# Convolution bands stored with four channels interleaved, read by TensorE with a step of four

## What was changed

The taps lie in memory in 64 sets of four channels, with the four channels of one position side by side. A row of four bands is then one run of 512 values instead of four runs of 128. The buffers take this order over, so the moving operand of a matmul takes every fourth value of a partition's run. The matmuls, their number, order and waits stay as they are.

```diff
-        self.W = sb("c_w", [128, self.S, 16, 128])
-        self.W2 = sb("c_w2", [32, self.S, 16, 32])
+        self.W = sb("c_w", [128, self.S, 4, 128, 4])
+        self.W2 = sb("c_w2", [32, self.S, 4, 32, 4])
...
-        sp.e.dma_start(self.W[:, i, :, :], bass.AP(self.taps.tensor, 16 * g * L, [[1, 128], [L, 16], [1, 128]])
-                       ).then_inc(self.bands_in[i], 16)
-        sp.e.dma_start(self.W2[0:32, i, :, :], bass.AP(self.taps.tensor, 16 * g * L + 128, [[1, 32], [L, 16], [1, 32]])
+        sp.e.dma_start(self.W[:, i].rearrange("p s t c -> p s (t c)"),
+                       bass.AP(self.taps.tensor, 16 * g * L, [[4, 128], [4 * L, 4], [1, 512]])).then_inc(self.bands_in[i], 16)
+        sp.e.dma_start(self.W2[0:32, i].rearrange("p s t c -> p s (t c)"),
+                       bass.AP(self.taps.tensor, 16 * g * L + 512, [[4, 32], [4 * L, 4], [1, 128]])
                        ).then_inc(self.bands_in[i], 16)
...
-                            self.W[:, i, n, :], start=(pair % 4 == 0), stop=True, skip_group_check=True)
+                            self.W[:, i, n // 4, :, n % 4], start=(pair % 4 == 0), stop=True, skip_group_check=True)
...
-                                  self.W2[0:32, i, n, :], start=False, stop=True, skip_group_check=True)
+                                  self.W2[0:32, i, n // 4, :, n % 4], start=False, stop=True, skip_group_check=True)
...
-        ... "taps": taps[order],
+        ... "taps": taps[order].reshape(64, 4, 287).transpose(0, 2, 1),
```

More of the change, by code:

```diff
@@ L2227 @@
     arrays = {
-        "x": a["L0_attn_x"], "w_in": a["L0_attn_w_in"].T[:, order], "b_in": a["L0_attn_b_in"][order], "taps": taps[order],
+        "x": a["L0_attn_x"], "w_in": a["L0_attn_w_in"].T[:, order], "b_in": a["L0_attn_b_in"][order], "taps": taps[order].reshape(64, 4, 287).transpose(0, 2, 1),
         "bab": np.concatenate([a["L0_attn_b_a"], a["L0_attn_b_b"]])[order].reshape(128, 2).T,
```

## What the kernel has to compute

```
def _causal_dw_conv(v, w, b):
    c = v.shape[1]
    k = w.shape[-1]
    y = lax.conv_general_dilated(v, w, window_strides=(1,), padding=[(k - 1, 0)],
                                 dimension_numbers=('NCH', 'OIH', 'NCH'), feature_group_count=c)
    return y + b[None, :, None]
...
xn = _layernorm(x, axis=-1)
s = _L0_attn_ref(xn, ...)
g = _silu(_L0_ffn_ref(xn, ...))
x = x + s * g
```

## The kernel as it stood

| | |
|---|---|
| median of three runs | 3045.24 us (3041.19 to 3048.21) |
| profiled execution, its own time | 3048.87 us |
| profiled execution, span | 3047.1 us |
| mean granted TensorE clock | 0.966 |
| TensorE busy | 2800.5 us (92%) |
| VectorE busy | 2257.6 us (74%) |
| ScalarE busy | 1815.1 us (60%) |
| from 84.7 to 145.1 us (convolution): TensorE, VectorE, ScalarE busy | 50.55, 37.85, 18.20 us |
| the same stretch: granted clock, DMA share | 0.93, 0.83 |

### Profiler output for the unedited kernel

The page is one execution under the profiler, slowest core; times in us unless marked ns, Lnnn a source line. Parts: engine busy times, 40 slices in busy tenths (PEclk is TensorE's granted clock), DMA queues, the critical chain, the costliest instruction groups (busy, mean ns, idle before and its releaser), DMA issues.

```text
span 3047.1 us, 55764 instructions
## 1 busy us (share of the span) xinstructions
PE 2800.5 (92%) x20844; PEld 1520.0 (50%) x20844; DVE 2257.6 (74%) x4557; ACT 1815.1 (60%) x4783; POOL 1444.8 (47%) x1802
## 2 busy tenths in 40 slices
PE   5878999998997999998894999998999999999997
PEld 4745666665443666665441566665233333333332
DVE  6557998984668989895565666664888888888882
ACT  6325776765324777775333666653477776777776
POOL 0029989993228999895221111112234444344332
PEclk8999999999998999999996999999799999999999
DMA  6711111111000111111001110102434334334230
GB/s 154 169 63 25 26 38 26 26 38 26 22 5 15 34 30 26 38 26 38 1 0 56 52 42 28 42 18 72 131 83 118 107 89 117 94 107 118 76 86 16
DMA packets 165821, 173.55 MB, mean 57 GB/s; under 512 B 22124, under 2 KB 153366, under 8 KB 161046
## 3 DMA queue, kind: packets, MB, share of 16 engines
q1 hardware_dynamic: 156958, 162.66, 20.3%
q10 hardware_dynamic: 8592, 7.31, 0.7%
HBM read 85.27 MB, written 55.31 MB: 46 GB/s over the span
## 4 chain that ended last, share of the span: by engine, by line
PE 77%; DVE 9%; ACT 7%; issue 3%; POOL 2%; DMA 1%; ACTq 0%; POOLq 0%; SPq 0%; DVEq 0%
PE ps L1735 8%; PE ps L1725 7%; PE ps L104 7%; PE ps L1669 7%; PE ps L541 6%; PE ps L590 4%; PE ps L576 4%; PE ps L608 4%; PE ps L568 3%; PE ps L554 3%; PE ps L843 3%; PE ps L854 3%; PE ps L863 3%; PE ps L1087 2%; ACT l_pm L631 2%
## 5 line engine op out<-in xcount | busy, mean ns | idle before, releaser
L1918 DVE TENSOR_REDUCE h_mx<-ps 128x1 f32<-128x512 f32 x1024 | 648.3, 683 | 87.0 <-PE ps L1669 86.3
L1852 ACT ACTIVATE h_pt<-ps 128x512 f32<-128x512 f32 x1024 | 549.1, 601 | 204.2 <-PE ps L1725 202.5
L631 ACT ACTIVATE l_pm<-ps,l_nmx 128x128 f32<-128x128 f32 x1024 | 360.6, 377 | 204.8 <-DVE l_nmx L711 204.8
L1669 PE MATMUL ps<-h_ks,h_qs 75*128 75x512 bf16 x1024 | 397.9, 391 | 9.2 <-DVE h_mx L1918 4.7
L1725 PE MATMUL ps<-h_qs,h_ks 75*128 75x512 bf16 x1024 | 388.0, 384 | 2.8 <-ACT h_pt L1852 2.5
L516 POOL TENSOR_TENSOR l_t<-l_t 128x1024 f32<-128x1024 f32 x128 | 302.7, 2365 | 49.5 <-DVE l_t L702 49.5
L480 POOL TENSOR_TENSOR l_pm<-l_pm,l_rc 128x1024 f32<-128x1024 f32 x128 | 243.1, 1899 | 117.8 <-DVE l_rc L728 116.3
L541 PE MATMUL ps<-l_wq,R 128*128 128x512 f32 x512 | 249.0, 611 | 29.2 <-DVE l_t L702 29.1
L1735 PE MATMUL ps<-h_pt,h_va 128*32 128x512 f32 x2048 | 272.4, 604 | 0.0
L509 POOL TENSOR_TENSOR l_t<-l_t,l_inv 128x1024 f32<-128x1024 f32 x128 | 243.8, 1904 | 0.0
L1725 PEld LDWEIGHTS ps<-h_qs,h_ks 75*128 75x128 bf16 x1024 | 98.8, 98 | 284.2 <-ACT h_pt L1852 182.5
(11 more groups left out here) (214 smaller groups left out, 5773.4 us busy)
## 6 DMA issues: line engine op xcount, KB each, us to landing
qk_scratch<-h_part SPq DMA_DIRECT2D x96, 384.0 KB, 3.5
h_qs<-qk_scratch SPq DMA_DIRECT2D x16, 1152.0 KB
h_ks<-qk_scratch SPq DMA_DIRECT2D x16, 1152.0 KB
c_w<-in_taps SPq DMA_DIRECT2D x16, 1024.0 KB, 7.9
l_vs<-l_vt SPq DMA_DIRECT2D x32, 512.0 KB, 5.7
l_vs<-l_vt SPq DMA_DIRECT2D x32, 384.0 KB, 3.7
a_xin<-in_x SPq DMA_DIRECT2D x16, 256.0 KB, 5.6
s_scratch<-m_s ACTq DMA_DIRECT2D x16, 256.0 KB, 4.2
```

The costliest lines, as they stand in the source:

```text
L631: ins = a.e.activation(self.PM[:, k, w8, :], ps[:, 4 + half, 128 * (w8 % 4):128 * (w8 % 4) + 128], ACT.Exp, bias=self.nmx[:, k, w8:w8 + 1] ...
L1669: pe.e.matmul(self.k.ps[:, at % 3, :], self.QS[k][:, h, 128 * qt:128 * qt + 128], self.KS[k][:, h, :], start=True, stop=True).then_inc(sel ...
L1852: a.e.activation(self.PT[:, key % 2, j, n, :], ps[:, 3 + at % 3, :], ACT.Exp, scale=1.0 / math.sqrt(8.0)).then_inc(self.exp, 1)
L1918: v.e.tensor_reduce(self.mx[:, b % 2, u:u + 1], self.k.ps[:, at % 3, :], AX, ALU.max, negate=True).then_inc(self.maxed, 1)
```

## Timing with the edit

The edit cost 0.6% of the run time.

The changed kernel took 3063.19 us (median of 6 runs, 3060.14 to 3070.2), the kernel before 3047.74 us beside it (6 runs, 3041.19 to 3048.64). The ratio is 1.006, with a 95% interval of 1.0048 to 1.0073: slower by 15.5 us. The profiled execution took 3060.14 us (span 3058.3 us) and is the fastest of its six, while the one of the kernel before, 3048.87 us (span 3047.1 us), lies just above the six beside it, so the two spans differ by 11.2 us only.

The account below looks back on a forecast made before the run. The prediction took VectorE and ScalarE to bound the kernel where the change acts: 16 x 3.48 us for the convolution, as before, and a difference near 0, giving 3044 us, 8 times in 10 between 3037 and 3068.

Parts of the forecast that it names:

- The convolution is paced by VectorE and ScalarE at 3.48 us a group: Convolution: add, sigmoid, gate, add form the chain, sigmoids 3.48 us apart; TensorE starts a group every 2.95 us.
- The cheaper transfers bring nothing: Convolution bands: TensorE's waits, up to 2.17 us, should shrink or go, but none lies on the path; difference near 0.
- The step in the moving operand is priced at nothing: Convolution matmuls: 16 B step, likened to transposes with a 512 B step, 161 ns each against 165 ns for ordinary ones.
- The rival, that the step halves the rate of the wide taps: Convolution's wide taps: 4.92 us a group, TensorE sets the pace, 23 us more, 3068 us; chance of slower 0.29.

## Review

### Why the prediction was right and wrong

The main cause of the 15.5 us (3047.74 to 3063.19 us) is the step of 16 B in the moving operand. It doubles the time of the wide taps from 1.90 to 3.78 us a group. Put alone into the kernel before, with the old transfers, it gave 3062.9 us; the new transfers alone, without the step, gave 3046.95 us beside 3046.24. A lower clock is not behind it, as TensorE was granted full clock (1.00) through all convolution matmuls of the changed kernel.

- **The convolution is paced by VectorE and ScalarE at 3.48 us a group, and TensorE has about 0.5 us to spare in each: right, and it decided the case.** Those are the times of the kernel before. This slack makes the transfers worthless, and it also sets how much of the step is seen. A group of TensorE grew from 2.95 to 4.87 us; what exceeds 3.48 us was added in each of 16 groups, 16 x 1.39 = 22 us. The convolution measured 21.2 us longer and, as it began 0.9 us earlier, ended 20.4 us later.
- **The cheaper transfers bring nothing: right.** With the new transfers and without the step, the DMA share in the convolution fell from 1.00 to 0.72 at the same GB/s, TensorE's 4.8 us of waits for bands went, and it finished some 6 us earlier. It then waited 11.37 us for VectorE, and the total stayed (ratio 1.0003, interval 0.9994 to 1.0012).
- **The step in the moving operand is priced at nothing: this is the step that failed.** The prediction's likeliest time, 3044 us, took the price from transposes that load a stationary operand with a step of 512 B, eight in 1.29 us, and held them to be no slower than ordinary ones, four in 0.66 us. That reading was wrong as well. The time of a run holds the whole length of its last matmul, about 0.3 us, whether the run has four or eight, so the two averages can't be compared. Eight ordinary transposes took 1.06 us in the same trace, with the clock at 1.00 in both places, so the row did show a price, 1.29 against 1.06 us. And it spoke of the other operand, and of a slower pace. A group's 16 wide matmuls are 32 instructions in the trace; one passes in 1.90 us / 32 = 59 ns, with two side by side in the halves of TensorE's columns, and with the step in 3.78 / 32 = 118 ns. The trace before had no strided moving operand of this kind, so its price could only be bounded, and the likeliest case should not have been zero.
- **The rival, that the step halves the rate of the wide taps, came true.** It was given a chance of 0.29 for slower. It forecast 4.92 us a group and 3068 us; the group took 4.87 us. Its total was 5 us too high, chiefly because it let nothing come back after the convolution. The measured time lay inside the range of 3037 to 3068 us, but only because its upper end was this rival's total.
- **About the 16-byte line.** A step of 8 B left the wide taps at 1.99 us, a step of 16 B gave 3.78 us. The Trainium skill (SBUF — State Buffer, Door 1: The DMA port swizzle) says that reads want at least two hits in a 16-byte line, and that each access which crosses to a new one pays a penalty; both steps agree with it. The same paragraph counts 4 fp32 as the distance one can stride for free, and for this operand the measurement decides against that: at a step of 4 fp32 the time doubled. That the line is the reason, and not merely a step above 8 B, was not tried by itself.
- **A part that the prediction did not hold at all: the clock.** The convolution ended 20.4 us later, but the profiled span grew by 11.2 us. Two stretches of unchanged code, through the first local-attention layer and from the end of the second, became 4.1 and 4.3 us shorter. At the end of each layer eight output matmuls took 6.27 and 6.33 us before, at a lower granted clock, and 3.70 us in both cases at full clock after. In the stretch through the first layer it isn't chance between two runs: it took 506.3 to 506.4 us in the three traces whose convolution ends near 145 us (the kernel before, the new transfers alone, the step of two), and 502.3 to 502.4 us in all three with the step of four. Neither is it the transfers, since two of these three had the old ones. Why the clock stays up there when everything comes 16 to 20 us later was not tried and stays open. A further 2.7 us does not go with the step: the rest of the kernel from about 2070 us on (2084 us in the changed kernel) took 976.7 us before and 974.0 us after, but 974.2 us with the new transfers alone and 976.9 us with the step alone. With the step alone the convolution ended 20.5 us later and the span grew by 15.4 us.

### What to carry to other kernels

Where TensorE's pace matters, keep the values of a moving operand adjacent, or at most two apart in float32. Here a step of two cost 5% of the wide taps' time, and a step of four doubled it, whatever the transfers looked like. Before making a transfer cheaper, look at whether the engine that waits for it is on the chain: here TensorE's waits of 4.8 us vanished and only moved behind the convolution. And price a new access pattern by a row with the same operand and a like pace, and compare rows of equal counts: here the strided stationary operand took 1.29 us for eight where ordinary ones took 1.06, while the strided moving operand doubled the time.

### What was unexpected of the hardware

The cost of the step falls on the wide matmuls alone. The narrow ones, with 32 values instead of 128, went only from 1.05 to 1.09 us a group with the same step; presumably something else than the moving values sets their pace, which was not tried.

A step in the stationary operand has a smaller price. In the kernel before, the loads of the transposes with a step of 512 B take 255 ns (median), those of the transposes in the local-attention layers 141 ns, and eight transposes take 1.29 us against 1.06 at full clock.

The granted clock at the end of the local-attention layers was not the same in kernels that run the same code there. With pauses alike to 0.01 us (1.00, 0.87 and 0.79 us against 1.00, 0.88 and 0.78 us), the clock fell in the kernel before and not in the changed one, which comes there 20 us later (16 in the second layer); all three traces with the step of four kept full clock there, and all three without it did not. Whether the time of arrival is the reason was not tried. So with the step alone a slowdown of 20.5 us in one stage showed as 15.4 us in the span, and a comparison of totals alone would have misjudged the cost of the step by a quarter.
